# Normalising the kept expert weights on ScalarE instead of VectorE in a routed adaptive-projection kernel

## The diff under test

`norm` moves from VectorE's program to ScalarE's, and from the end of slot 5 to slot 6 (after `xt_high`, ahead of `kept_high` and `x_high`). The two multiplications for `kept_twice` become two ScalarE multiplications with a per-partition scale. The one multiplication for `w_sum` becomes two, one for each sample, so the semaphore that `finish` waits for counts by two.

```diff
+            def norm(m, o):      # in ScalarE's program
+                i = 4 * m + o
+                wait(act, kept_t_in_ps, i)
+                act.wait_ge(inv_ready, i + 1)
+                for r in range(2):
+                    act.mul(kept_twice[:, r, :, :], e_kept[:, r, :].unsqueeze(1).to_broadcast([P, 2, E]),
+                            inv_sums[:, 0, r:r + 1]).then_inc(kept_ready, 1)
+                wait(act, finished, SLOTS * (i - 1))
+                for r in range(2):
+                    act.mul(w_sum[:, o % 2, r:r + 1], sums[:, 0, r:r + 1],
+                            inv_sums[:, 1, r:r + 1]).then_inc(w_sum_ready, 1)
...
                     if new:
                         xt_high(m, i, v)
+                    if mid and v == 6:
+                        norm(m, i - 1)
                     if mid and v == 7:
                         kept_high(m, i - 1)
...
-            def norm(m, o):      # in VectorE's program
-                i = 4 * m + o
-                wait(dve, kept_t_in_ps, i)
-                dve.wait_ge(inv_ready, i + 1)
-                for r in range(2):
-                    dve.tensor_scalar(kept_twice[:, r, :, :],
-                                      e_kept[:, r, :].unsqueeze(1).to_broadcast([P, 2, E]),
-                                      inv_sums[:, 0, r:r + 1], None, ALU.mult).then_inc(kept_ready, 1)
-                wait(dve, finished, SLOTS * (i - 1))
-                dve.tensor_tensor(w_sum[:, o % 2, :], sums[:, 0, :], inv_sums[:, 1, :],
-                                  ALU.mult).then_inc(w_sum_ready, 1)
...
-                    dve.wait_ge(w_sum_ready, 4 * m + o + 1)
+                    dve.wait_ge(w_sum_ready, 2 * (4 * m + o) + 2)
...
-                    if mid and v == 5:
-                        norm(m, i - 1)
```

## The program it belongs to

```python
W = weights[condition]                               # (64, 128, 128)
h = jnp.einsum('bct,bcd->bdt', x, W)                 # x is (64, 128, 2048) f32
flat = h.reshape(T, H)                               # T = 64*128 tokens, H = 2048
scores = jax.nn.softmax(jnp.einsum('th,eh->te', flat, router_weight) + router_bias, axis=-1)
topk_w, topk_idx = jax.lax.top_k(scores, 8)
w_sum = topk_w.sum(axis=-1, keepdims=True)
w_dense = zeros.at[arange(T)[:, None], topk_idx].add(topk_w)     # (T, 64)
out = x + flat * w_sum + jnp.einsum('te,eh->th', w_dense, expert_bias)
```

## The kernel as it stood

| quantity | value |
|---|---|
| time, median of 3 | 633.47 us |
| span of the profiled execution | 631.5 us |
| TensorE matmul busy | 588.9 us (93%) |
| VectorE busy | 508.1 us (80%) |
| GpSimd busy | 377.1 us (60%) |
| ScalarE busy | 340.7 us (54%) |
| mean granted TensorE clock | 0.988 |
| HBM traffic | 137 MB, 217 GB/s |

### One profiled run, no edit

The page is one execution under the profiler, slowest core; times in us unless marked ns, Lnnn a source line. Parts: engine busy times, 40 slices in busy tenths (PEclk is TensorE's granted clock), DMA queues, the critical chain, the costliest instruction groups (busy, mean ns, idle before and its releaser), DMA issues.

```text
span 631.5 us, 12839 instructions
## 1 busy us (share of the span) xinstructions
PE 588.9 (93%) x3600; PEld 502.0 (79%) x3600; DVE 508.1 (80%) x1092; ACT 340.7 (54%) x645; POOL 377.1 (60%) x391
## 2 busy tenths in 40 slices
PE   6679999999999999999999999999999999999977
PEld 5568888888888888888888888888888888888855
DVE  3768878888888888887788888788888788888884
ACT  3735556556555555565555555645655555556531
POOL 0256665665756565656566666566576556565664
PEclk9879999999999999999999999999999999999998
DMA  8905576566567556567556557656656655656334
GB/s 286 343 39 203 204 261 235 200 233 219 210 237 257 194 213 239 201 224 266 206 209 248 191 209 266 228 204 232 214 208 243 247 196 221 234 200 230 133 133 166
DMA packets 28865, 137.07 MB, mean 217 GB/s; under 512 B 3314, under 2 KB 3314, under 8 KB 20722
## 3 DMA queue, kind: packets, MB, share of 16 engines
q1 hardware_dynamic: 28850, 136.88, 59.7%
HBM read 69.76 MB, written 67.11 MB: 217 GB/s over the span
## 4 chain that ended last, share of the span: by engine, by line
POOL 40%; issue 38%; PE 10%; POOLq 7%; DVE 2%; ACT 1%; DMA 1%; ACTq 0%; DVEq 0%
POOL x_lo L601 35%; POOLq L586 6%; POOL w_sb L591 3%; PE zt_ps L279 2%; POOL w_hl L587 2%; PE xt_ps L266 2%; PE p_ps L327 1%; PE p_ps L332 1%; PE p_ps L328 1%; PE p_ps L333 1%; PE p_ps L329 1%; DMA x_sb<-L_ffn_router_weight 1%; DVE kept_twice L498 1%; POOLq L600 0%; POOLq L587 0%
## 5 line engine op out<-in xcount | busy, mean ns | idle before, releaser
L601 POOL TENSOR_TENSOR x_lo<-x_sb,x_hi 128x512 fp32r<-128x512 f32 x256 | 323.0, 1288 | 206.6 <-ACT x_hi L386 206.6
L378 ACT CAST xt_hi<-xt_ps 128x512 fp32r<-128x512 f32 x256 | 150.0, 587 | 198.9 <-PE xt_ps L266 193.0
L452 DVE TENSOR_TENSOR xt_lo<-xt_ps,xt_hi 128x512 fp32r<-128x512 f32 x256 | 174.9, 685 | 95.4 <-ACT xt_hi L378 95.4
L520 DVE SCALAR_TENSOR_TENSOR out_sb<-p_ps,w_sum,x_sb 128x512 f32<-128x512 f32 x256 | 189.5, 740 | 12.2 <-PE p_ps L333 10.4
L266 PE MATMUL xt_ps<-ident,x_sb 128*128 128x128 f32 x1024 | 155.5, 277 | 0.8 <-DMA x_sb<-x 0.8
L327 PE MATMUL p_ps<-x_hi,w_hl 128*128 128x512 f32 x256 | 122.4, 478 | 15.2 <-DVE out_sb L520 13.5
L386 ACT CAST x_hi<-x_sb 128x1024 fp32r<-128x1024 f32 x128 | 134.4, 1052 | 1.6 <-PE p_ps L333 1.6
L266 PEld LDWEIGHTS xt_ps<-ident,x_sb 128*128 128x128 f32 x1024 | 123.9, 143 | 13.5 <-DMA x_sb<-x 1.2
L279 PE MATMUL zt_ps<-xt_hi,router_hl 128*128 128x256 f32 x512 | 129.4, 285 | 0.9 <-DVE xt_lo L452 0.9
L279 PE MATMUL zt_ps<-xt_lo,router_hl 128*128 128x256 f32 x512 | 129.0, 284 | 0.0
L332 PE MATMUL p_ps<-expert_hl,kept_t_hi 128*128 128x512 f32 x256 | 104.3, 407 | 0.0
(11 more groups left out here) (40 smaller groups left out, 357.8 us busy)
## 6 DMA issues: line engine op xcount, KB each, us to landing
out<-out_sb SPq DMA_DIRECT2D x128, 512.0 KB, 3.5
x_sb<-x SPq DMA_DIRECT2D x62, 1024.0 KB, 5.7
x_sb<-x SPq DMA_DIRECT2D x4, 512.0 KB, 7.0
out_sb<-L_ffn_expert_bias SPq DMA_DIRECT2D x2, 512.0 KB, 11.7
x_sb<-L_ffn_router_weight SPq DMA_DIRECT2D x1, 512.0 KB, 5.3
bias_sb<-L_ffn_router_bias SPq DMA_DIRECT2D x1, 32.0 KB, 8.8
cond_sb<-itok_B SPq DMA_DIRECT2D x1, 0.2 KB
out_sb<-L_cond_weights SPq DMA_DIRECT2D x1, 0.5 KB, 10.5
```

Source lines behind the costliest of these rows:

```text
L378: act.copy(xt_hi[:, n % 2, :, r, :], xt_ps[v % 4][:, :].rearrange("p (q c) -> p q c", c=P)).then_inc(xt_hi_ready, 1)
L452: dve.tensor_tensor(xt_lo[:, n % 2, :, r, :], xt_ps[v % 4][:, :].rearrange("p (q c) -> p q c", c=P), xt_hi[:, n % 2, :, r, :].bitcast(F32) ...
L520: dve.scalar_tensor_tensor(out_sb[:, r, cols], p_ps[n % 2][:, :], w_sum[:, o % 2, r:r + 1], x_sb[:, (2 * o + r) % XRING, cols], ALU.mult, ...
L601: pool.tensor_tensor(x_lo[:, r, cols], x_sb[:, (2 * o + r) % XRING, cols], x_hi[:, r, cols].bitcast(F32), ALU.subtract).then_inc(x_lo_read ...
```

## Forecast, written ahead of the run

The prediction took TensorE to set the pace, with two waits behind `norm`: 0.48 and 0.18 us, 0.66 us a step, over about 30 steps 20 us. So 633.5 - 20 = 613.5 us, range 608 to 622 us.

## On the chip

The kernel now needs 6.9% less time.

The kernel after takes 589.49 us (median of four runs, 588.36 to 590.77), the kernel before in the same comparison 633.50 us: a ratio of 0.9308, 95% interval 0.929 to 0.9326. That is 44.0 us less; 20 us less had been forecast. The span of the profiled execution falls from 631.5 to 589.0 us.

A forecast was written before the change was run, and what follows sets the result against it.

The forecast's parts named there:

- TensorE sets the pace: Steady part, 100 to 560 us: TensorE sets the pace, 24.5 steps of about 18.7 us.
- the waits for the bank and for `kept_twice` both go: TensorE's waits behind `norm`, 0.48 us a step for `finish` to free a bank and 0.18 us for `kept_twice`, should vanish.
- ScalarE absorbs the work: ScalarE's four products, 1.4 us at most, shift `x_hi` by about 1.2 us; its 160.8 us idle before `xt_hi` should absorb that.
- The way to a slower kernel: ScalarE's four instructions take 1.25 us each or reload a function: about 1 us a step on TensorE, 645 us; slower 0.05.
- The sum of 0.66 us a step: TensorE's saving: 0.48 us for the bank plus 0.18 us for `kept_twice`, 20 us over about 30 steps.
- It waits at only two places: From 100 to 560 us TensorE waits for other engines only for `finish` (11.6 us) and `kept_twice` (4.3 us), each once a step.

## Looking back

### Why the prediction was right in direction and wrong in size

**The cause of the gain.** The kernel before lost 1.30 us in each step of 18.76 us on TensorE, because three small VectorE instructions (two products for `kept_twice`, one for `w_sum`) each waited until GpSimd's running subtraction of 1.25 us, for `x_lo`, was over. In the timeline of GpSimd its subtractions run back to back beside them:

```profile
315.00 5.01 POOL L601 TENSOR_TENSOR x_lo<-x_sb,x_hi 128x512 fp32r<-128x512 f32 x4 [2.33 <-ACT x_hi L386]
```

The three were drawn 0.58, 1.32 and 1.25 us long in that step and held VectorE for 3.0 us, from 315.79 to 318.79 us, and TensorE then waited at three places. With GpSimd held back until these products were done, and nothing moved, the kernel took 588.0 us: the three took 0.28, 0.28 and 0.15 us. With them on ScalarE it takes 589.5 us. The prediction saw that the three are long for their size and did not say why. The Trainium skill, in "SBUF — State Buffer", section "Who interferes with whom", says that GpSimd has only the port pair that it shares with VectorE, that `tensor_scalar` can enter a mode that uses that pair, and that a VectorE instruction with two SBUF inputs contends with a GpSimd instruction that reads SBUF; the later one blocks fully. The trace agrees: 1.26 us for a 128x2 product beside GpSimd, 0.15 us without, while the reciprocal with one small input took 0.18 us beside a subtraction.

**That TensorE sets the pace: right.** The chain of waits of the kernel before names GpSimd for 40%, but from 100 to 560 us no wait of TensorE is put down to it: its subtractions acted through VectorE. TensorE's own waits, once taken away, shortened the step by their full cost, and in the kernel after TensorE is 95% of the chain.

**That the waits for the bank and for `kept_twice` both go: right.** The first was L327, the first matmul of a projection, waiting until VectorE's `finish` had emptied its PSUM bank; the second was L311, the transposition of `kept_twice`. In the kernel after, the table of TensorE's waits is empty from 100 to 520 us. `kept_twice` alone on ScalarE gives 589.1 us, the whole gain: the `w_sum` product left on VectorE is then no obstacle. `w_sum` alone on ScalarE gives 603.8 us: the wait for the bank goes, that for `kept_twice` stays.

**That ScalarE absorbs the work: right.** The four instructions take 0.97 us from the first start to that of the next `x_hi` (1.4 us at most was said), no table is reloaded, and TensorE waits for none of it in the steady part. The way to a slower kernel, 1.25 us for each of ScalarE's instructions, did not come: they took 0.40 us (0.35 had been estimated) and 0.29 us.

**The sum of 0.66 us a step: wrong, and this is the step that failed.** It priced the waits by the idle time ahead of L327 (0.48 us) and L311 (0.18 us); the step shortened by 1.30 us. That idle time begins where the matmul before ends in the trace. But matmuls overlap: one of 512 columns is drawn 394 ns long and the next one starts after 230 ns. When a wait breaks the stream, the drawn tail of the last matmul counts as busy, where without the wait the next one would already run. The four transposes ahead of both places are drawn 0.60 us long; without a wait L327 starts 0.36 us after the first of them, and L311 0.44 us. So 0.24 and 0.16 us of tail hide in the busy time. By starts the same waits cost 0.73 us at L327 and 0.34 + 0.06 us at L311 and behind it. The run with `kept_twice` alone left on VectorE shows it with no other wait in the step: the idle row says 0.175 us a step, the step is 0.41 us longer. The Trainium skill warns in "Perfetto Trace Analysis", section "Identifying the Most-Contended Engine", that matmul busy share is not a good measure of how close a kernel is to its peak, as matmuls are pipelined; the trace agrees, for TensorE's busy time fell from 588.9 to 569.0 us with the same 3600 matmuls.

**"It waits at only two places": wrong by one.** The third was L332, the first matmul of a projection that uses the turned weights, waiting for `kept_t_lo`, 0.16 us a step. It has no idle time in the matmul's row at all; it shows in the row of the weight load ahead of it on the page before, and in the mean of 407 ns where L329, the same size, has 396:

```profile
L332 PE MATMUL p_ps<-expert_hl,kept_t_hi 128*128 128x512 f32 x256 | 104.3, 407 | 0.0
...
L332 PEld LDWEIGHTS p_ps<-expert_hl,kept_t_hi 128*128 128x128 f32 x256 | 48.2, 188 | 19.6 <-DVE kept_t_lo L507 10.0
```

The table of waits of the kernel before lists all three places, 100 to 560 us, if it is asked for the weight loads (`issue` means that no releaser was seen):

```profile
PEld p_ps L327 <- issue: 17.2, 24, 0.7
PEld scores_ps L311 <- DVE kept_twice L498: 10.0, 24, 0.4
PEld p_ps L332 <- DVE kept_t_lo L507: 7.9, 24, 0.3
```

A step, these are 0.72, 0.42 and 0.33 us. The first two come within 0.02 us of the price by starts; the third is twice its price, so this row too has to be held against the starts.

Summed by starts: 0.73 + 0.40 + 0.16 = 1.29 us a step, 39 us over 30 steps. The rest of the 42.5 us of span is in the first and last steps, where, among others, four waits of L327's weight load for `x_lo` (2.9 us) are gone.

**What stays open.** Repeating the three products on VectorE into unread tiles, with ScalarE's still used, was to show the cost of VectorE's occupation alone. It gave 599.8 us where 617 was expected: the last product slipped in ahead of GpSimd and took 0.15 us, so that VectorE was held for 1.9 us. A wait instruction ahead of that product was not the reason (600.1 us with it, and 633.7 us when it was moved in the kernel before). The traces suggest that GpSimd's third subtraction then comes later, after a later `x_hi`; that was not tried by itself and is not shown.

### What to carry to other kernels

Price a wait on TensorE by the distance from start to start, against the same pair of instructions in a slot without a wait; the idle time in the matmul's row was less here (0.48 against 0.73 us, 0.175 against 0.41 us), and a short wait had none (0.16 us). Ask for the waits of the weight loads too: their table had all three places. Look at VectorE instructions that are long for their size: where they end with GpSimd's, what helped here was another engine for them, or another moment for GpSimd: one wait on GpSimd (588.0 us) was worth as much as moving the work (589.5 us). Keep the result that TensorE reads next away from that meeting first: `kept_twice` alone was the whole gain.

### What the runs showed of the hardware

A VectorE product of 128x128 with a per-partition scale took 0.28 us with GpSimd waiting; beside its subtractions the first of two took 0.58 us, as a subtraction was already under way, and the second 1.32 us. A product of 128x2 took 0.15 and 1.26 us. When the product started 0.05 us behind a subtraction it took 1.25 us, and when it started 0.08 us ahead of one, 0.15 us. `finish`, with one large input from PSUM and one from SBUF, took 0.74 us in the median beside a subtraction and without: it was not held. On ScalarE a product of 128x1 took 0.29 us and one of 128x128 0.40 us.
